# Projecting and normalising a second token group inside the last attention head, and reordering the end of a transformer layer

### Which function is being tuned?

```python
def layer(x):                                   # x: 4 sequences x 1024 tokens x 128
    q, k, v = x @ Wq.T + bq, x @ Wk.T + bk, x @ Wv.T + bv      # 16 heads of 64
    q, k = apply_rope(q, k)
    attn = softmax(q @ k.T / sqrt(64))          # per sequence and head
    x = layernorm(x + (attn @ v) @ Wo.T + bo)
    shared = (silu(x @ w1.T) * (x @ w2.T)) @ w3.T               # hidden 512
    s = sigmoid(x @ router_w.T)                 # 8 experts, the top 2 of s + bias
    gates = s * one_hot(top_k(s + expert_bias, 2)).sum(-2)
    h = silu(x @ w12[e, :128].T) * (x @ w12[e, 128:].T) * gates[e]   # 8 experts of 128
    return layernorm(x + shared + sum_e(h[e] @ w3[e].T))
```

### Which lines change?

- In the last head the four projections of group 1 (`project(1, u)`) come after scores 2, 3, 5 and 6 in place of 9, 11, 13 and 15. Group 0's transposition comes after score 8 in place of 10, its router one place earlier.
- VectorE sums and normalises group 1 right after group 0's, before the feed-forward loop. It also makes the last copy of the attention's output, which ScalarE made; ScalarE calculates the first tanh before it loads the Silu table. Group 1's transposition comes at block 3 (4 for its copies) in place of 5 (6).
- Pool makes `w_lo`, the remainders of the up weights, before the scaling of head 60, in place of after it, and group 1's power before the scaling of head 63.
- In the last group Pool makes the gate products of five experts and VectorE those of the other three.
- At the end VectorE sums the last tile before it finishes the other three, so that the sum stands between the two powers.

```diff
@@ -49,6 +49,8 @@
 
 ORDER = [8, 9, 10, 11, 0, 1, 2, 3, 4, 5, 6, 7]
 TAIL = 8
+
+POOL_GATES = 5
 
 RECIP_AT = (5, 7)
 ROUTE_STEPS = 15
@@ -288,6 +290,7 @@
         gate_stored = sem("gate_stored")
         gate_in = [sem("gate_in_%d" % e) for e in range(NE)]
         gated = sem("gated")
+        gated_last = sem("gated_last")
         h_full = sem("h_full")
         silu_done = sem("silu_done")
         hid_done = sem("hid_done")
@@ -669,51 +672,51 @@
                 projections(g, 1)
                 product(g - 1, 1, 6)
                 score(g, 2)
+                if g == NB * NH - 1:
+                    project(1, 0)
                 product(g - 1, 1, 7)
                 next_scores(g, 1)
                 score(g, 3)
+                if g == NB * NH - 1:
+                    project(1, 1)
                 score(g, 4)
                 next_scores(g, 2)
                 score(g, 5)
+                if g == NB * NH - 1:
+                    project(1, 2)
                 product(g, 0, 0, 1, 2)
                 score(g, 6)
+                if g == NB * NH - 1:
+                    project(1, 3)
                 score(g, 7)
                 next_scores(g, 3)
                 product(g, 0, 3)
                 projections(g, 7)
                 score(g, 8)
+                if g == NB * NH - 1:
+
+                    pe.wait_ge(c_done, 1)
+                    x1_tr(0)
                 next_scores(g, 4)
                 score(g, 9)
                 product(g, 0, 4)
-                if g == NB * NH - 1:
-                    project(1, 0)
                 score(g, 10)
                 product(g, 0, 5, 6, 7)
                 next_scores(g, 5)
-                if g == NB * NH - 1:
-
-                    pe.wait_ge(c_done, 1)
-                    x1_tr(0)
                 score(g, 11)
-                if g == NB * NH - 1:
-                    project(1, 1)
                 score(g, 12)
                 projections(g, 12)
                 next_scores(g, 6)
                 product(g, 1, 0, 1)
                 score(g, 13)
                 product(g, 1, 2)
+                score(g, 14)
                 if g == NB * NH - 1:
-                    project(1, 2)
-                score(g, 14)
+                    router(0)
                 next_scores(g, 7)
                 product(g, 1, 3)
-                if g == NB * NH - 1:
-                    router(0)
                 score(g, 15)
                 product(g, 1, 4)
-                if g == NB * NH - 1:
-                    project(1, 3)
 
             for n in range(NB * PAIRS):
                 even_head(2 * n)
@@ -750,6 +753,8 @@
 
                 if c < NSH:
                     pe.wait_ge(hid_done, G * NBLK + c + 1)
+                elif G == NG - 1 and c - NSH >= POOL_GATES:
+                    pe.wait_ge(gated_last, c - NSH - POOL_GATES + 1)
                 else:
                     pe.wait_ge(gated, G * NE + c - NSH + 1)
                 if c == 0 and G > 1:
@@ -783,7 +788,7 @@
                     if c == 7:
                         gates_tr(G)
                     if G < NG - 1:
-                        if c == (8 if G else 5):
+                        if c == (8 if G else 3):
                             x1_tr(G + 1)
                         if c == (11 if G else 8):
                             router(G + 1)
@@ -862,9 +867,17 @@
 
             def sums_and_moments(G):
 
+                residual_sums(G)
+                first_moments(G)
+
+            def residual_sums(G):
+                if G:
+                    dve.wait_ge(x1_done, G)
                 dve.wait_ge(y_full, G + 1)
                 dve.tensor_tensor(z[:], projected.rearrange("p (t d) -> p t d", t=GT),
                                   crow[:].unsqueeze(1).to_broadcast([P, GT, D]), ALU.add).then_inc(z_done, 1)
+
+            def first_moments(G):
                 dve.wait_ge(z_done, G + 1)
                 for u in range(GT):
                     ins = dve.bn_stats(stat1[:, u, :], z[:, u, :])
@@ -922,12 +935,15 @@
                         dve.wait_ge(c_done, 1)
                     if g == NB * NH - 1 and u == 3:
                         normalise(0)
+            residual_sums(1)
             x1tb_evac(0)
             dve.wait_ge(x1t_b, 1)
             dve.tensor_copy(x1T[:, 0, :], flipped).then_inc(x1t_r, 1)
+            first_moments(1)
             add_logits(0)
+            normalise(1)
+            copy_out(NB * NH - 1, 1)
             reciprocals(NB * NH - 1, 1)
-            sums_and_moments(1)
 
             def up(G, c):
                 i = G * NBLK + c
@@ -947,6 +963,14 @@
                     ins = dve.bn_stats(stat2[:, u, :], sum2[:, G % 2, u, :])
                 ins.then_inc(stat2_done, 1)
                 moments(G + 1, 0, GT)
+
+            def last_sums(first, end):
+                for u in range(first, end):
+                    dve.wait_ge(yp_full, NG + u)
+                    dve.tensor_tensor(sum2[:, 1, u, :], Y_LAST[u], x1[:, (NG - 1) * GT + u, :], ALU.add).then_inc(sum_done, 1)
+                    dve.wait_ge(sum_done, NG + u)
+                    ins = dve.bn_stats(stat2[:, u, :], sum2[:, 1, u, :])
+                ins.then_inc(stat2_done, 1)
 
             def moments(count, first, end):
                 dve.wait_ge(stat2_done, count)
@@ -1018,25 +1042,24 @@
                     if G < NG - 1:
                         if G and c == 4:
                             sums_and_moments(G + 1)
-                        if c == (6 if G else 1):
+                        if G and c == 6:
                             normalise(G + 1)
-                        if c == (9 if G else 6):
+                        if c == (9 if G else 4):
                             x1tb_evac(G + 1)
             ends(NG - 2)
+            for e in range(POOL_GATES, NE):
+
+                dve.wait_ge(gate_in[e], NG * 16)
+                at = hid[1][NSH + e]
+                dve.tensor_tensor(at, at, gate_b[:, e, :], ALU.mult).then_inc(gated_last, 1)
             finish(0, NG - 1, 0, GT)
 
             dve.wait_ge(stored[1], (NG // 2 - 1) * 16)
-            for u in range(GT):
-                dve.wait_ge(yp_full, NG + u)
-                dve.tensor_tensor(sum2[:, 1, u, :], Y_LAST[u], x1[:, (NG - 1) * GT + u, :], ALU.add).then_inc(sum_done, 1)
-                dve.wait_ge(sum_done, NG + u)
-                ins = dve.bn_stats(stat2[:, u, :], sum2[:, 1, u, :])
-                if u >= GT - 2:
-                    ins.then_inc(stat2_done, 1)
-                if u == GT - 2:
-                    moments(NG, 0, GT - 1)
-                    finish(1, NG, 0, GT - 1)
+            last_sums(0, GT - 1)
+            moments(NG, 0, GT - 1)
+            last_sums(GT - 1, GT)
             moments(NG + 1, GT - 1, GT)
+            finish(1, NG, 0, GT - 1)
             finish(1, NG + 1, GT - 1, GT)
 
 
@@ -1107,18 +1130,17 @@
                         copy_half(g - 1, 1)
                     if s == 10:
                         copy_half(g, 0)
-            copy_half(NB * NH - 1, 1)
-
+
+            act.wait_ge(logit_done, 1)
+            act.activation(sig1[:], logit[:], ACT.Tanh, scale=0.5).then_inc(tanh_done, 1)
 
             act.activation(warm[:], power[:], ACT.Silu)
 
             for G in range(NG):
                 for c in range(NBLK):
                     i = G * NBLK + c
-                    if c == 0:
-
-                        if G:
-                            silu_block(G, c)
+                    if G and c == 0:
+                        silu_block(G, c)
                         act.wait_ge(logit_done, G + 1)
                         act.activation(sig1[:], logit[:], ACT.Tanh, scale=0.5).then_inc(tanh_done, 1)
                     if G == 0 or c:
@@ -1128,7 +1150,7 @@
                         if G:
                             act.wait_ge(gate_stored, G * 16)
                         act.activation(gate_t[:], projected[0:NE * GT, 0:P], ACT.Copy).then_inc(gate_t_done, 1)
-                    if G < NG - 1 and c == (9 if G else 6):
+                    if G < NG - 1 and c == (9 if G else 4):
                         act.wait_ge(x1t_b, G + 2)
                         act.activation(x1T[:, (G + 1) % 2, :], flipped, ACT.Copy).then_inc(x1t_r, 1)
 
@@ -1206,9 +1228,9 @@
             scale(NB * NH - 5, 1)
             pool.wait_ge(ld_w, 64)
             pool.tensor_copy(w_hi[:], raw_w[:]).then_inc(w_split, 1)
-            scale(NB * NH - 4, 0)
             pool.wait_ge(w_split, 1)
             pool.tensor_tensor(w_lo[:], raw_w[:], w_hi[:].bitcast(F32), ALU.subtract).then_inc(w_split, 1)
+            scale(NB * NH - 4, 0)
             scale(NB * NH - 3, 1)
 
             def rsqrt1(G):
@@ -1222,14 +1244,14 @@
 
             rsqrt1(0)
             scale(NB * NH - 2, 0)
+            rsqrt1(1)
             scale(NB * NH - 1, 1)
-            rsqrt1(1)
             for G in range(NG):
                 if G > 1:
                     rsqrt2(G - 1, 0, GT)
                 if 0 < G < NG - 1:
                     rsqrt1(G + 1)
```

(2 more changed lines are left out.)

### What did one profiled run look like?

The page is one execution under the profiler, slowest core; times in us unless marked ns, Lnnn a source line. Parts: engine busy times, 40 slices in busy tenths (PEclk is TensorE's granted clock), DMA queues, the critical chain, the costliest instruction groups (busy, mean ns, idle before and its releaser), DMA issues.

```text
span 881.4 us, 20799 instructions
## 1 busy us (share of the span) xinstructions
PE 843.7 (96%) x8058; PEld 528.3 (60%) x8058; DVE 786.8 (89%) x1125; ACT 694.9 (79%) x1430; POOL 631.6 (72%) x399
## 2 busy tenths in 40 slices
PE   3979999999999999999999999999998999999996
PEld 0245555555555555555555555555565798888885
DVE  5969999999999999999999999999996867777864
ACT  2469999999999999999999999999996333333330
POOL 2578888988888888888889888888651445434445
PEclk8789999999999999999999999999999999999999
DMA  5244333323333233333333332333312223332123
GB/s 165 54 137 100 71 70 73 69 65 76 82 73 76 65 77 66 64 77 83 71 74 68 76 66 65 77 80 73 66 52 25 97 97 110 109 109 88 63 87 114
DMA packets 80228, 70.72 MB, mean 80 GB/s; under 512 B 53506, under 2 KB 57858, under 8 KB 80002
## 3 DMA queue, kind: packets, MB, share of 16 engines
q1 hardware_dynamic: 80130, 69.39, 32.7%
HBM read 22.86 MB, written 2.23 MB: 28 GB/s over the span
## 4 chain that ended last, share of the span: by engine, by line
POOL 44%; PE 21%; issue 20%; DVE 9%; DMA 3%; SPq 1%; ACT 1%; POOLq 0%; DVEq 0%; ACTq 0%
POOL qk_rope L1168 13%; POOL qk_cos L1157 13%; POOL qk_swap L1161 7%; POOL qk_raw L1150 7%; PE ring L729 4%; PE pE L729 4%; DVE nmax L838 4%; PE pE L761 4%; POOL stage L1144 3%; PE pO L761 3%; PE pE L567 2%; PE ring L451 2%; PE ring L538 1%; DMA nmax_t<-nmax 1%; PE pO L479 1%
## 5 line engine op out<-in xcount | busy, mean ns | idle before, releaser
L838 DVE TENSOR_REDUCE nmax<-ring 128x1 bf16<-128x1024 f32 x512 | 600.7, 1219 | 25.2 <-PE ring L451 18.1
L1097 ACT ACTIVATE prob<-pE 128x512 bf16<-128x512 f32 x1024 | 557.4, 706 | 14.3 <-PE pE L567 13.2
L567 PE MATMUL pE<-qk_aug 128*128 128x512 bf16 x1024 | 355.3, 382 | 8.1 <-DMA qk_aug<-nmax_t 4.9
L451 PE MATMUL ring<-qk_aug 128*128 128x512 bf16 x1024 | 311.8, 387 | 10.2 <-DMA qk_aug<-qk_rope 6.9
L479 PEld LDWEIGHTS pO<-vt,prob 128*128 128x128 bf16 x4096 | 209.3, 98 | 123.0 <-ACT o_sum L1063 11.2
L479 PE MATMUL pO<-vt,prob 128*128 128x65 bf16 x4096 | 245.2, 194 | 0.9 <-DVE o_sum L844 0.9
L1161 POOL TENSOR_TENSOR qk_swap<-qk_swap,sin 128x1024 bf16<-128x1024 bf16 x62 | 131.6, 2124 | 74.5 <-DMA qk_swap<-qk_raw 74.5
L567 PEld LDWEIGHTS pE<-qk_aug 128*128 128x128 bf16 x1024 | 99.3, 97 | 103.1 <-ACT prob L1097 45.3
L1157 POOL TENSOR_TENSOR qk_cos<-qk_raw,cos 128x1024 bf16<-128x1024 bf16 x62 | 131.7, 2126 | 21.1 <-DVE qk_rope L833 12.2
L1168 POOL TENSOR_TENSOR qk_rope<-qk_cos,qk_swap 128x1024 bf16<-128x1024 bf16 x62 | 131.6, 2123 | 9.2 <-POOL qk_swap L1161 5.6
L451 PEld LDWEIGHTS ring<-qk_aug 128*128 128x128 bf16 x1024 | 87.0, 98 | 60.2 <-DVE nmax L838 13.7
(11 more groups left out here) (155 smaller groups left out, 791.8 us busy)
## 6 DMA issues: line engine op xcount, KB each, us to landing
qk_swap<-qk_raw SPq DMA_DIRECT2D x128, 128.0 KB, 2.3
qk_aug<-qk_rope SPq DMA_DIRECT2D x128, 128.0 KB, 2.3
arena<-gates SPq DMA_DIRECT2D x64, 256.0 KB, 5.0
out_dram<-sum SPq DMA_DIRECT2D x7, 256.0 KB, 2.3
raw_w<-in_w_upT SPq DMA_DIRECT2D x4, 384.0 KB, 3.8
qk_aug<-nmax_t SPq DMA_DIRECT2D x64, 2.0 KB
xtok<-in_xtok SPq DMA_DIRECT2D x1, 1024.0 KB
nmax_t<-nmax SPq DMA_TRANSPOSE x63, 2.3
```

What stands on the lines that cost most here:

```text
L451: mm = pe.matmul(ring[:, r, half * 512:half * 512 + 512], q_aug[:, par, h, q * P:q * P + P], k_aug[:, par, h, half * 512:half * 512 + 512] ...
L567: pe.matmul(pE[:, at % SLOTS, :], k_aug[:, g // 2 % 2, g % 2, s % 8 * P:s % 8 * P + P], q_aug[:, g // 2 % 2, g % 2, s // 8 * HALF:s // 8 * ...
L838: dve.tensor_reduce(nmax[:, hp, q:q + 1], ring[:, r, :], AX.X, ALU.max, negate=True).then_inc(max_done, 1)
L1097: act.activation(prob[:, s % PBUF, :], pE[:, at % SLOTS, :], ACT.Exp, scale=SCALE).then_inc(e_done, 1)
```

### What were the times without the change?

| | before |
|---|---|
| time, median of 3 | 881.65 us (880.46 to 883.17) |
| the profiled execution | 883.2 us, span 881.4 us |
| PE busy | 843.7 us (96%) |
| DVE busy | 786.8 us (89%) |
| ACT busy | 694.9 us (79%) |
| POOL busy | 631.6 us (72%) |
| last head | about 658.8 to 670.3 us |
| first expert group alone (G = 0) | about 670.8 to 686.2 us |
| last group's down products | 862.3 to 874.0 us |

### What was expected?

Bounds: TensorE and ScalarE in the last head, ScalarE, VectorE and TensorE passing blocks in the first expert group, a serial VectorE chain at the end. 0.9 + 1.4 + 1.0 + 0.5 + 1.7 = 5.5 us off: 876.2 us, range 872.8 to 879.4.

### What happened to the run time?

New time over old: 0.9953, so close to no change.

The changed kernel takes 877.77 us (median of 21 runs, 875.37 to 880.63), the kernel before, run beside it, 882.01 us (880.31 to 884.42). The ratio is 0.9953 with a 95% interval of 0.9945 to 0.9960: 0.5% faster, about 4.2 us. The profiled execution has a span of 876.6 us, where that of before had 881.4 us.

A forecast was written before the change was run, and what follows sets the result against it.

The forecast's parts named there:

- The last head and the table load: Last head to first Silu: earlier remainders and projections take 0.9 us off, VectorE's copy with earlier table load 1.4 us.
- the projections fill TensorE's waits: Last head: group 1's moved projections fill TensorE's waits, part of the 0.9 us; the projections themselves only move.
- the remainders' part: Last head: remainders on Pool held VectorE's tiny cast for 5.49 us; making them earlier is part of the 0.9 us.
- a tanh before the load: Before the expert part: the table load follows the last exponential and a short tanh, part of 1.4 us off.
- The relief of VectorE in the first expert group: First expert group: VectorE loses group 1's statistics and normalisation, behind a TensorE wait of 0.81 us; about 1.0 us off.
- The middle: Groups in the middle of the expert part: they keep their order, so 0 us.
- The split of the gate products: Last group: five gate products on Pool and three on VectorE are ready before Pool's eighth was; 0.5 us off.
- The fear that VectorE and Pool exclude each other: Last group: VectorE's three gate products and Pool's five lock each other out; part of the 884.5 us case, slower 0.04.
- The last tile's sum between the powers: End: last tile's sum, statistics and power pass during three tiles' power and finish; last finish about 1.7 us sooner.
- The feared loss: Attention's path: earlier remainders delay row maxima; with the gate lockout, gains vanish and 2.5 us are added, 884.5 us; slower 0.04.

### Why was the prediction right, and where it missed?

The change was forecast to take 5.5 us off. The medians say 4.2 us, the two profiled executions 4.8 us. The direction and the places were right; two terms of the sum were far off, and their errors have opposite signs.

The main cause of the outcome is the end of the kernel: from the first of the last group's down products to the end it took 19.06 us before and 16.11 us after, 2.95 of the 5.14 us by which the two traces differ from a reciprocal of VectorE near 650.6 us on, and with the end alone put back it took 18.90 us. VectorE stood there in a fixed order: it waited 7.11 us for Pool's power of group 6, which stood behind eight gate products, and then for two more powers one after the other, with the last tile's sum only behind the first of these. The second part, 2.11 us, is the last head and the start of the expert part.

**The last head and the table load, forecast 0.9 + 1.4 us to the first Silu.** From that reciprocal to the first Silu the traces say 21.78 us before and 19.44 after: 2.34 us, near the forecast 2.3. The terms are less exact than their sum: put back one at a time, ScalarE's copy ahead of the load (and with it the tanh behind the load) costs 0.97 us and the late remainders 0.77 us, and the remaining 0.60 us go with neither alone and were not taken apart. That the projections fill TensorE's waits was part of the argument, and it brought nothing: with the projections, sums and normalisation of group 1 at their old places and the rest kept, the first Silu came 0.18 us sooner, and TensorE's wait of 0.91 us was gone all the same, because VectorE's copy came 1.02 us sooner after the reciprocal in both kernels. The reason for the remainders' part was right: in the kernel before a cast of 8 columns took 5.49 us beside Pool's 6.72 us subtraction and ended at 658.46 us, 0.03 us after it; it took 0.16 us once the subtraction was earlier, where seven row maxima took 8.01 us beside it against 8.00 without. The Trainium skill, in "SBUF — State Buffer", section "Who interferes with whom", says that one port pair is shared by VectorE and GpSimd as an exclusive lock, that a cast can need it and that a reduction on trn2 never does; this trace agrees. That a tanh before the load costs no load of its own also held: between the last exponential and the first Silu the changed trace has one load, of 1.28 us, behind the tanh. The Trainium skill, in "ScalarE: Activation LUTs", section "Table sets: the hidden batching unit", lists exp and tanh in one set, and the trace agrees.

**The relief of VectorE in the first expert group, forecast 1.0 us.** This step failed: from the first Silu to the first down product it was 14.94 us before and 15.17 after. Two things were overlooked. First, the earlier Silu and the relief are not two gains to add. With the Silu early and group 1's statistics still ahead of VectorE's first product, this stretch took 17.08 us, and all that was won before it had shrunk to 0.38 us. Moving group 1 into the last head takes 1.73 us off from there (36.34 to 34.61 us from the reciprocal to the first down product), and part of that is the early Silu's own gain, which counts only now: with group 1 early, ScalarE's copy and the load alone are worth 0.96 us over this whole way, with group 1 late they and the remainders together were worth 0.38. So over the whole way 3.3 us were forecast and 2.11 came. Second, the change also moved group 1's transposition to block 3. ScalarE's copy of it then stands ahead of a Silu and waits 1.78 us for a copy of VectorE that follows three routing steps, and TensorE waits 1.26 us. With the transposition and its copies left two blocks later the stretch took 14.55 us: 0.62 us that the change gives away.

**The middle, forecast 0.** From the first down product to the first of the last group 175.18 and 175.10 us: right, as far as this stretch shows it, since it varied from 174.65 to 175.18 us among kernels with the same code there.

**The split of the gate products, forecast 0.5 us.** Mis-sized: it is worth 1.43 us, since with all eight on Pool and the new order kept the end took 17.54 us instead of 16.11. TensorE's part, 0.59 us, was seen. What was not: Pool reached the power of group 6 sooner (5.08 us after the last group's first down product, against 8.27), so that VectorE's finish of that group no longer stood ahead of the last group's sums (first tile's sum at 868.87 us, 2.19 us ahead of the last matmul; 0.60 us ahead in the kernel before), another 0.90 us. The fear that VectorE and Pool exclude each other was justified: of VectorE's three products the last took 0.68 us, the two that ran while Pool multiplied 1.47 and 1.75, and Pool's last 1.74 where it had been 1.27. Even so all were ready before TensorE asked for them.

**The last tile's sum between the powers, forecast 1.7 us.** With Pool's eight gates in both, the old and the new order differ by 1.69 us in the time from the last matmul to VectorE's last instruction, as forecast. The stretch behind it, with the last store, takes 0.27 us longer in the trace, where two stores follow close on each other, so 1.4 us of it reach the end. That the closeness of the stores is the reason for the 0.27 us was not tried apart.

**The sum.** The start gave 2.11 us for 3.3 forecast, the end 2.95 for 2.2. That the two misses have opposite signs and leave the traces at 5.14 us for 5.5 is luck; the two spans differ by 4.8 us with the 0.34 us of scatter that lies ahead of the change, and the medians by 0.6 us less, for which no run shows a reason. The feared loss, row maxima delayed by the earlier remainders, did not come: from Pool's cast of the up weights to the reciprocal it is 10.48 us with the subtraction there and without.

### What carries over to other kernels?

When a wait is shortened, look at which engine takes the freed result next and what still stands ahead on it: here a first Silu 2.5 us earlier was worth 0.4 us until VectorE's list was cleared too. In a tail where one engine goes back and forth with another for tiny powers, put the last piece of work between the two trips, and look at what delays the first trip. And moving a step earlier can cost when the engine that copies its result has pacing work behind that copy: here the same transposition two blocks later, where VectorE's copy follows a product directly and not three routing steps, made the group 0.62 us shorter.

### What did the runs show of the hardware?

Eight kernels with the same code up to Pool's cast of the up weights came to it between 638.73 and 641.37 us, one profiled execution each. From that cast to the reciprocal all eight took 10.48 us. So the scatter of 2.6 us lies wholly ahead of the change. Behind it stretches of up to 20 us repeat within 0.02 us between kernels with the same work there; the exceptions are the middle of 175 us, with 0.5 us of scatter, and the last down products where TensorE waits for Pool's last gate product, with 0.2 us. This is why parts of under 1 us could be read in the traces and not in the medians.
